# Graph attention with a dense and an expert feed-forward: products of the merge in PSUM, one pair of projection banks

### What does this kernel compute?

```python
s = einsum('nhc,nhc->nh', Qh, Kh) / sqrt(32)
src, dst = concatenate([src, loops]), concatenate([dst, loops])
alpha = leaky_relu(s[src] + s[dst], 0.2)
e = exp(alpha - segment_max(alpha, dst)[dst])
a = e / segment_sum(e, dst)[dst]
attn = segment_sum(Vh[src] * a[:, :, None], dst).reshape(N, 256)
h = batch_norm(x + attn @ Wo + bo)
h = batch_norm(h + relu(h @ W1 + b1) @ W2 + b2)
# then a top-2-of-6 expert feed-forward; residuals around both
```

### Which lines change?

The product of `combine` is written to a new PSUM tile `psP` of two banks and no longer to `attn`; the sum reads `psP` and `selfp` and writes `attn`. There is one `psP`, so each product after the first waits for the sum before it. `psO` has two banks in place of four, and the projection of chunk m waits for the bias adds of chunk m - 1 and no longer m - 2.

```diff
-    psO = [[a.ps(f"psO{k}{i}", [P, 512]) for i in range(2)] for k in range(2)]
+    psO = [a.ps(f"psO{i}", [P, 512]) for i in range(2)]
+    psP = a.ps("psProduct", [P, MC, D])
...
         def project(m, k, tiles):
             pe.wait_ge(aT_ready, m * DC + DC)
             for o in range(DC):
-                if m >= 2:
-                    pe.wait_ge(resid_done, (m - 2) * DC + o + 1)
+                if m >= 1:
+                    pe.wait_ge(resid_done, (m - 1) * DC + o + 1)
                 for c in range(DC):
-                    last = nc.tensor.matmul(psO[k][o][:, 0:tiles * P], wts["wo"][:, c, o * P:(o + 1) * P],
+                    last = nc.tensor.matmul(psO[o][:, 0:tiles * P], wts["wo"][:, c, o * P:(o + 1) * P],
...
             out = attn[:, k, 0:tiles, :]
-            c.link(nc.vector.tensor_tensor(heads(out), heads(home[:, t, 0:D]), bcast(ex[:, 0, t, :].unsqueeze(3), [P, tiles, HEADS, HD]), ALU.mult))
+            product = psP[:, 0:tiles, :]
+            if m >= 1:
+                dve.wait_ge(attn_ready, m)
+            c.link(nc.vector.tensor_tensor(heads(product), heads(home[:, t, 0:D]), bcast(ex[:, 0, t, :].unsqueeze(3), [P, tiles, HEADS, HD]), ALU.mult))
             dve.wait_ge(self_ready, m + 1)
-            nc.vector.tensor_tensor(out, out, selfp[:, k, 0:tiles, :], ALU.add).then_inc(attn_ready, 1)
+            nc.vector.tensor_tensor(out, product, selfp[:, k, 0:tiles, :], ALU.add).then_inc(attn_ready, 1)
...
-                nc.vector.scalar_tensor_tensor(h, psO[k][o][:, 0:tiles * P], wts["bo"][:, o:o + 1], h, ALU.add, ALU.add).then_inc(resid_done, 1)
+                nc.vector.scalar_tensor_tensor(h, psO[o][:, 0:tiles * P], wts["bo"][:, o:o + 1], h, ALU.add, ALU.add).then_inc(resid_done, 1)
```

### Where does the old version spend its time?

How to read it: one execution, slowest core, us unless ns; L and a number is a source line. 1 busy time by engine, 2 the same in 40 slices (tenths; PEclk the granted TensorE clock), 3 DMA queues, 4 the chain that set the end, 5 groups by cost and what they waited for, 6 DMA issues and landing times. The chain is left out here.

```text
span 1103.0 us, 14794 instructions
## 1 busy us (share of the span) xinstructions
PE 810.7 (74%) x3650; PEld 518.8 (47%) x3650; DVE 696.7 (63%) x1806; ACT 503.0 (46%) x1260; POOL 546.4 (50%) x580
## 2 busy tenths in 40 slices
PE   4599448777677787776877873889977349999940
PEld 2356234444444554444544441434445238888830
DVE  7666438878777888778787877952238552222226
ACT  0233566566565675666665730211126234444420
POOL 2011577777777777777777721300000026777620
PEclk9899658989988889899798988889988759999985
DMA  5011664444334344444443310072002112222248
GB/s 174 10 49 49 160 205 109 109 109 109 108 108 109 106 109 109 109 109 109 109 109 108 108 37 0 1 224 93 0 1 81 39 39 72 95 93 96 86 124 263
DMA packets 66296, 105.78 MB, mean 96 GB/s; under 512 B 16281, under 2 KB 49070, under 8 KB 66222
## 3 DMA queue, kind: packets, MB, share of 16 engines
q0 software_dynamic: 25152, 70.42, 22.9%
q1 hardware_dynamic: 41070, 34.50, 9.8%
HBM read 87.94 MB, written 16.93 MB: 95 GB/s over the span
## 5 line engine op out<-in xcount | busy, mean ns | idle before, releaser
L601 POOL DMA_INDIRECT steps_rows<-node_table,plan_step_srcI x416 | 397.1, 955 | 135.5 <-issue 124.6
L971 PE MATMUL steps_psHome<-steps_rows,steps_hotHome 128*128 128x272 f32 x832 | 310.8, 487 | 63.6 <-DVE edges_home L757 33.2
L757 DVE TENSOR_TENSOR edges_home<-edges_home,steps_psHome 128x272 f32 x416 | 179.8, 432 | 97.8 <-PE steps_psHome L971 70.8
L971 PEld LDWEIGHTS steps_psHome<-steps_rows,steps_hotHome 128*128 128x128 f32 x832 | 155.3, 220 | 149.6 <-DVE edges_home L757 82.7
L645 ACT ACTIVATE steps_away<-plan_iota,plan_negRel 128x128 bf16<-128x128 f32 x416 | 132.0, 389 | 0.0
L836 DVE TENSOR_TENSOR steps_rows<-steps_rows,steps_psExp 128x1024 f32<-128x1024 f32 x104 | 126.2, 1214 | 0.3 <-ACT steps_psExp L672 0.3
L1795 POOL DMA_INDIRECT experts_xg<-x_rows,dense_gatherI x54 | 61.2, 1133 | 93.9 <-POOLq L1980 77.8
L680 ACT CAST steps_hotHome<-steps_hot 128x512 f32<-128x512 bf16 x104 | 64.2, 617 | 68.7 <-PE steps_psHome L971 68.7
L1801 POOL DMA_INDIRECT expert_rows<-experts_zo,dense_scatterI x54 | 53.4, 989 | 36.8 <-DVE experts_zo L1860 29.5
L252 PE MATMUL project_psQKV<-nodes_wqkv,project_xnT_ring 128*128 128x512 f32 (+1 forms) x200 | 69.6, 492 | 0.0
L648 ACT ACTIVATE steps_hot<-steps_away 128x512 bf16<-128x512 bf16 x104 | 65.5, 630 | 3.3
(11 more groups left out here) (324 smaller groups left out, 1278.8 us busy)
## 6 DMA issues: line engine op xcount, KB each, us to landing
steps_rows<-node_table,plan_step_srcI POOLq DMA_INDIRECT x416, 2.8
experts_z<-expert_rows SPq DMA_DIRECT2D x12, 512.0 KB, 8.8
node_table<-project_qkv SPq DMA_DIRECT2D x25, 132.0 KB, 1.7
edges_x_rows<-node_table SPq DMA_DIRECT2D x1, 3200.0 KB
edges_x_rows<-in_x_dram SPq DMA_DIRECT2D x1, 3072.0 KB
dense_xN<-in_x_dram SPq DMA_DIRECT2D x1, 3072.0 KB
dense_ew<-in_L_ffn_expert_w_dram SPq DMA_DIRECT2D x4, 768.0 KB
x_rows<-route_x SPq DMA_DIRECT2D x6, 512.0 KB, 2.9
```

Source lines behind the costliest of these rows:

```text
L601: pool.indirect_dma_start(rows[b % RING][:, s, 0:ROW], None, io["table"], bass.IndirectOffsetOnAxis(plan["srcI"][:, b * SB + s:b * SB + s ...
L757: nc.vector.tensor_tensor(h, h, psHome[(k * SB + s) % BANKS][:, 0:HOME], ALU.add).then_inc(home_added, 1)
L971: nc.tensor.matmul(psHome[(k * SB + s) % BANKS][:, 0:HOME], hotHome[:, s // G % 2, s % G, :], rows[k][:, s, :], start=True, stop=True).the ...
```

### How long did it take before?

| | |
|---|---|
| median of three runs | 1104.4 us |
| the profiled execution | 1104.72 us, span 1103.0 us |
| mean granted TensorE clock | 0.873 |
| busy share TensorE, VectorE, ScalarE, GpSimd | 74%, 63%, 46%, 50% |
| the merge | 677.1 to 725 us |
| VectorE's products `attn`, 128x1024 | 6, mean 1.21 us |
| VectorE's sums `attn`, 128x1024 | 6, mean 2.03 us |
| GpSimd's products `selfp`, 128x1024 | 6, mean 2.39 us |
| VectorE's bias adds, 128x512 | 12, mean 0.75 us |

### What happened to the run time?

The kernel needs nearly the same time, 0.28% less.

| | before | after |
|---|---|---|
| median, 16 runs each | 1104.35 us | 1101.34 us |
| ratio, 95% interval | | 0.9972 [0.9962, 0.9982] |
| the profiled execution, its span | 1104.72, 1103.0 us | 1099.71, 1098.0 us |
| the merge begins | 677.12 us | 676.76 us |
| the merge's length | 50.19 us | 48.36 us |

The merge's length runs from VectorE's first instruction in it to the first scaling of the dense feed-forward (727.31 us before, 725.12 us after). The kernel is 0.28% faster, 3.0 us, with an interval of 2.0 to 4.2 us. The merge, measured in one profiled execution of each kernel, is 1.83 us shorter, and all of that is there by the second bias add.

The account below looks back on a forecast made before the run. The prediction took VectorE and GpSimd taking turns to bound the merge's start, and VectorE the later chunks. 2.7 us released, less 0.6 for half clock and 0.1 for drains, gave 2.0 us: 1102.4 us, range 1101.0 to 1104.4.

Parts of the forecast that it names:

- The second sum ends 2.7 us earlier: Merge's start: with the product in PSUM the second sum ends near 690.7 us instead of 693.43, releasing TensorE 2.7 us earlier.
- The first projection may stay at half clock: First projection in the merge: TensorE at half clock until about 696.6 us, so an earlier start returns 0 to 1.4 us.
- The single pair of banks costs little: Merge's projections: the bias add of the chunk before has emptied the first bank before the transposes end.
- The strongest way to slower: Merge: each projection waits 0.75 us for a bias add in six chunks, 4.5 us against 2.0, giving 1106.9 us; slower 0.05.
- New drains of about 0.1 us: Merge's start: new drains between the first sums and products cost about 0.1 us.
- If GpSimd wins the turn ahead of the second product: Merge's start: GpSimd goes ahead of VectorE's second product, and only about 0.8 us of the gain remains.
- Later chunks gain nothing: Later merge chunks: GpSimd starts after the sum; VectorE sets the pace at 4.9 us a chunk, TensorE idle 0.36 us.
- The sum: 2.0 us: Whole kernel: 2.7 - 0.6 - 0.1 = 2.0 us gained, 1102.4 us; chances 0.42 faster, 0.53 within 0.2%, 0.05 slower.

### Why was the prediction right in the merge and short for the kernel?

The main cause of the gain, and the one part of it that is shown, 1.8 of the 3.0 us: at the merge's start VectorE's first three sums no longer wait for GpSimd's next product to end, so the second sum ends 2.72 us earlier. A sum of two SBUF tiles that is issued while GpSimd's product runs ends only 1.08 us after that product (2.82 us for work of 1.22); with one input in PSUM it took 1.22 or 1.23 us in all three cases beside GpSimd. With the changed kernel's product tile alone put back into SBUF, the first two sums took 2.85 and 2.82 us again, the merge 50.57 us in place of 48.36, and the kernel 1103.7 us against 1104.1 of the kernel before. The Trainium skill, "SBUF — State Buffer", section "SBUF: two separate sides", has the two engines share a pair of ports under an exclusive lock, which a VectorE operation with two SBUF inputs needs against a GpSimd operation that reads SBUF, and which is held for the whole instruction; the traces agree, with 2.82 us before and 1.22 us after.

Point by point:

- *The second sum ends 2.7 us earlier.* Right: 2.72 us (16.31 us into the merge before, 13.59 after). The product, which still reads two SBUF tiles, was expected to wait for GpSimd and go next; it did, with 1.59 and 1.49 us.
- *The first projection may stay at half clock and give back 0 to 1.4 us, 0.6 in the sum.* The mechanism was right, the size 0.88 us: from the second chunk's transposes to the second bias add it took 7.01 us after, 6.13 before. With extra matmuls that keep TensorE at full clock in both kernels, the merges differ by 2.71 us and not 1.83. The 0.88 us are of one execution each: the same stretch took 6.49 us with the single pair of banks alone and 6.40 with the product tile back in SBUF, where the clock rose 20.3 us into the merge and not 19.6. Against these, 0.5 to 0.6 us were given back and the merge gained 2.2. The clock's rise was taken as fixed in time (about 696.6 us), and it is not: it came near 695.4 after the change.
- *The single pair of banks costs little.* Right. Alone it left the kernel at 1.0003 [0.9993, 1.0013] of the time before, and from the second bias add on the merge takes 27.69 us in the kernel before, 27.70 after, 27.68 with the pair alone. The strongest way to slower, 4.5 us of waits for bias adds, did not happen: the one wait that came is of 0.40 us in the last chunk, off VectorE's path.
- *New drains of about 0.1 us.* The size was right, but they cost nothing. With the product tile in SBUF and the same waits, the second sum ended 0.13 us later than in the kernel before. In the changed kernel the second product, issued at 687.50, had to wait for GpSimd until 688.0 anyway, and the second sum arrived 2.72 us earlier in full.
- *If GpSimd wins the turn ahead of the second product, only 0.8 us remains.* It did not: VectorE's product was issued at 687.50, GpSimd's next at 687.98.
- *Later chunks gain nothing.* Right: TensorE idles 0.37 us a chunk, 0.36 before.
- *The sum: 2.0 us, 1102.4 us in all, and within 0.2% a little likelier than faster.* For the merge the sum was near, 1.83 us, by some luck: what was given back was 0.3 us too small and the drains 0.1 us too large. The kernel gained 3.0 us (2.0 to 4.2), 0.28%, so the outcome held a little less likely came. The step that failed is the tacit one, that what the merge gains is all that the kernel gains: by the medians some 1.2 us came from elsewhere, though the interval's lower end is hardly more than the merge's own gain.

Where the rest came from is only partly seen. TensorE comes to the dense feed-forward after some 5 us of idleness, at half clock. In the profiled execution before, it stayed there until between 733 and 735 us, 5 to 7 us into that stage; after the change until between 729 and 731 us, 3 to 5 us into it. All eight profiles follow. The extra matmuls are TensorE's, at the merge's start, and nobody reads them; "kept at full clock" has them end in time for the first transposes and fills the gap behind these, too. The columns are the merge, the first layer of the feed-forward (from its first matmul to its last), and the stretch from that first matmul to the last of the routing's transposes:

| kernel | merge | first layer | to the routing's last transpose |
|---|---|---|---|
| before | 50.19 us | 87.0 us | 123.3 us |
| before, single pair of banks alone | 50.54 us | 85.5 us | 124.4 us |
| after, product tile back in SBUF | 50.57 us | 87.2 us | 123.5 us |
| before, 30 extra matmuls | 50.30 us | 85.5 us | 124.4 us |
| before, TensorE kept at full clock | 48.64 us | 87.2 us | 123.5 us |
| after | 48.36 us | 85.7 us | 121.4 us |
| after, 30 extra matmuls | 46.59 us | 85.6 us | 121.2 us |
| after, TensorE kept at full clock | 45.93 us | 85.6 us | 121.1 us |

The first layer alone is not it: two kernels without the change have the short one. But they lose it again in the routing, and the whole stretch parts the kernels cleanly: 121.1 to 121.4 us in the three with the product in PSUM, 123.3 to 124.4 in the five with it in SBUF, at least 1.9 us less. Nothing in this stretch was edited. What differs there in the traces is when TensorE's clock rises and falls: with the single pair alone it fell to half a second time, at about 847 us (0.83 in the window from 846 to 848, 0.50 in the next), while in the kernel after it was 1.00 from 832 to 850 us. With the merge's 1.8 us these 1.9 us make 3.7, inside the interval of 2.0 to 4.2. With one profile for each kernel, and without a run that shifts this stretch alone, that is a strong hint and no proof; why the shorter merge should bring it stays open. The stages ahead of the merge, which the change does not touch, also differ by up to 3.5 us between profiles (the merge began between 674.6 and 678.1 us), and so only a stage's own length, and not the span of one profile, could carry the explanation.

### What carries over to other kernels?

Where VectorE and GpSimd work side by side, look at the same operation with and without GpSimd beside it: a mean of 2.03 us that is made of 1.22 and 2.82 is a wait and no rate, and moving one input of the operation to PSUM takes it away. What that is worth is read from the stretch in which the two overlap and VectorE leads the chain; here 4.9 us less of busy time gave 1.83 us. Work that is released earlier may meet a TensorE whose clock is not yet up, so take the clock of that stretch into the sum; and since the moment at which the clock rises moved by up to 1.6 us within the merge from one profile to the next (18.7 to 20.3), give that term a range.

### What did the runs show of the hardware?

- In both cases seen here the turn went to the engine that asked first, by 0.03 us. With the product tile back in SBUF, GpSimd's product began at 693.29 and VectorE's at 693.32, which then took 2.97 us: it waited 1.9 us and worked 1.1. In the changed kernel with 30 extra matmuls ahead of TensorE's first transposes GpSimd's product began at 692.18, the third product at 692.21, and it took 2.97 us as well. The wait did not vanish by moving it from the sum to the product.
- TensorE's granted clock fell from full to half after 2.31 us without work (1.00 in the window to 693 us, 0.58 in the next), in the kernel before with 30 extra matmuls ahead of the first transposes. Without them it held longer at the merge's start, where TensorE stopped work at 675.6 us in the kernel before and 675.3 after, and the clock fell between 679 and 680 and between 678 and 679 (0.83 and 0.67). With gaps of at most 0.6 us, after one of 1.50 us ahead of the first extra matmul, it stayed at 1.00 through the merge's start.
- TensorE still had its full clock when the merge began. Kept at work from there on, by matmuls that nobody reads, it took 1.55 us off the merge of the kernel before (50.19 to 48.64) and 2.43 us off that of the kernel after (48.36 to 45.93).
